# A depthwise convolution on TensorE: four of five taps in one product on four groups of 32 columns

## What was changed

A copy `xq` of the tile is made by 16 transfers a tile: it holds each channel four times, in partition group q shifted by q columns, for one group r of 32 channels at a time. A product with weights of 128 x 32 (`taps`) then adds four taps for 32 channels; four such products fill the four column groups of a block. The fifth tap stays a full product. The last column of tap 3 is missing in the copy and is added by a product of one column. The right edge columns move from GpSimd to VectorE, ScalarE does three of the third pass's gelus some places later, and some small buffers share memory, to make room.

```diff
+        xq = sb("xq", [P, 4, NCH, TT], BF16)
...
+            def quads(k):
+                if k >= 1:
+                    key = ("a", k - 1, 3)
+                    sync.wait_ge(s_full[slot[key][0]], slot[key][1] + 1)
+                    sync.wait_ge(s_halo, k)
+                else:
+                    sync.wait_ge(s_lead, 1)
+                sync.wait_ge(s_cast, k + 1)
+                for q in range(4):
+                    w = TT if q < 3 else TT - 1
+                    for r in range(4):
+                        sync.dma_start(out=xq[32 * q:32 * q + 32, r, :, 0:w],
+                                       in_=xnb[k % 2][32 * r:32 * r + 32, :, q:q + w]).then_inc(s_xq, 16)
...
             for i in range(12, NT):
                 ring_load(i)
+            quads(0)
...
                     mean_spread(k + 2)
+                if k + 1 < NT:
+                    quads(k + 1)
                 if k + 3 < NT:
                     mr_load(k + 3)
...
-            for i in range(40):
-                d = pool.affine_select(
+            for i in range(16):
+                c = SV_CW + 5 * (i // 2) + 3 + i % 2
+                pool.affine_select(
...
             def halo(k):
-                if k + 1 < NT:
-                    pool.wait_ge(s_xn, k + 2)
-                    pool.tensor_copy(out=xnb[k % 2][:, :, TT + 2:TT + 4], in_=ct(xn[(k + 1) % 3])[:, :, 0:2])
...
+                pool.wait_ge(s_xn, k + 1)
+                if k >= 1:
+                    pool.wait_ge(s_ev, 4 * k)
+                pool.tensor_copy(out=xnb[(k + 1) % 2][:, :, 0:2],
+                                 in_=ct(xn[k % 3])[:, :, TT - 2:TT]).then_inc(s_halo, 1)
...
                     keep_u(k + 1, 0)
-                    gelu_pre(k, 2, 1)
                     for j in range(1, 4):
                         gelu_u(k + 1, j)
                     keep_u(k + 1, 1)
-                    gelu_pre(k, 2, 2)
-                    gelu_pre(k, 2, 3)
+                    for j in range(1, 4):
+                        gelu_pre(k, 2, j)
...
+            def right_edge(k):
+                if k >= 2:
+                    dve.wait_ge(s_ev, 4 * (k - 1))
+                if k + 1 < NT:
+                    dve.wait_ge(s_xn, k + 2)
+                    dve.tensor_copy(out=xnb[k % 2][:, :, TT + 2:TT + 4],
+                                    in_=ct(xn[(k + 1) % 3])[:, :, 0:2]).then_inc(s_right, 1)
...
                 if e == 0:
-                    pe.wait_ge(s_halo, k + 1)
-                for t in range(5):
-                    i = pe.matmul(out=o, lhsT=diag[:, e * 5 + t, :], rhs=xnb[k % 2][:, e, t:t + TT],
-                                  start=False, stop=(t == 4))
+                    pe.wait_ge(s_xq, 256 * (k + 1))
+                for r in range(4):
+                    pe.matmul(out=o[32 * r:32 * r + 32, :], lhsT=taps[:, 4 * e + r, :], rhs=xq[:, r, e, :],
+                              start=False, stop=False, skip_group_check=True)
+                if e == 0:
+                    pe.wait_ge(s_right, k + 1)
+                pe.matmul(out=o[:, TT - 1:TT], lhsT=diag[:, 2 * e, :], rhs=xnb[k % 2][:, e, TT + 2:TT + 3],
+                          start=False, stop=False, skip_group_check=True)
+                i = pe.matmul(out=o, lhsT=diag[:, 2 * e + 1, :], rhs=xnb[k % 2][:, e, 4:TT + 4],
+                              start=False, stop=True, skip_group_check=True)
```

More of the change, by code:

```diff
@@ L41 @@
 SV_G3 = 86
-SV = 88
+SV_C4 = 88
+SV = 120
 def build_nc():
@@ L135, in build_nc @@
         w4b = sb("w4b", [P, 2, P], BF16)
-        gw2b = sb("gw2b", [P, 4, 256], BF16)
-        gw3b = sb("gw3b", [P, 2, P], BF16)
-        diag = sb("diag", [P, 40, P], BF16)
+        diag = sb("diag", [P, 16, P], BF16)
+        taps = sb("taps", [P, 32, 32], BF16)
+        fold = sb("fold", [P, 32], F32)
+        xq = sb("xq", [P, 4, NCH, TT], BF16)
         svec = sb("svec_s", [P, SV], F32)
@@ L154, in build_nc @@
         gch2b = sb("gch2b", [P, 2], BF16)
-        bnst = sb("bnst", [P, 4, 2, 6], F32)
-        sd = sb("sd", [P, NB], F32)
         stat = sb("stat", [P, NT, 2, 2], F32)
         mrT = [sb(f"mrT{i}", [P, 32], F32) for i in range(2)]
-        rm = sb("rm", [P, NB], F32)
         rmsum = sb("rmsum", [P, 1], F32)
@@ L185, in build_nc @@
         ring = [xr[0], xr[1], Zb, vs_flat, xn[2]]
+        gw2b = xsum
+        gw3b = h3[0][:, :, 0:P]
+        bnst = kt[0][:, 0:48].rearrange("p (a b c) -> p a b c", a=4, b=2)
+        sd = kt[1][:, 0:NB]
+        rm = kt[1][:, NB:2 * NB]
         z_sb = scanb[:, 0, :]
@@ L198, in by_tile @@
         def by_tile(t):
-            return t[:].rearrange("p (t b) -> p t b", b=2)
+            return t[:, :].rearrange("p (t b) -> p t b", b=2)
         s_small = sem("s_small")
@@ L244, in build_nc @@
         s_halo = sem("s_halo")
+        s_right = sem("s_right")
+        s_xq = sem("s_xq")
+        s_lead = sem("s_lead")
+        s_fold = sem("s_fold")
         s_scan = sem("s_scan")
@@ L374, in _ @@
             pool.wait_ge(s_small, 32)
-            for i in range(40):
-                d = pool.affine_select(
+            for i in range(16):
+                c = SV_CW + 5 * (i // 2) + 3 + i % 2
+                pool.affine_select(
                     out=diag[:, i, :],
-                    in_=svec[:, SV_CW + i:SV_CW + i + 1].broadcast_to([P, P]),
+                    in_=svec[:, c:c + 1].broadcast_to([P, P]),
                     pattern=[[1, P]], compare_op=ALU.is_equal, fill=0.0,
                     base=0, channel_multiplier=-1)
-            d.then_inc(s_diag, 1)
-            def halo(k):
-                if k + 1 < NT:
-                    pool.wait_ge(s_xn, k + 2)
-                    pool.tensor_copy(out=xnb[k % 2][:, :, TT + 2:TT + 4], in_=ct(xn[(k + 1) % 3])[:, :, 0:2])
[L388 to L394, removed]
+            pool.wait_ge(s_id, 2)
+            pool.tensor_add(out=fold[:], in0=ident[:, 0:32], in1=ident[:, 32:64]).then_inc(s_fold, 1)
+            for q in (2, 3):
+                pool.wait_ge(s_fold, q - 1)
+                pool.tensor_add(out=fold[:], in0=fold[:], in1=ident[:, 32 * q:32 * q + 32]).then_inc(s_fold, 1)
+            pool.wait_ge(s_fold, 3)
+            pool.tensor_mul(out=taps[:], in0=fold[:].unsqueeze(1).broadcast_to([P, 32, 32]),
+                            in1=svec[:, SV_C4:SV_C4 + 32].unsqueeze(2).broadcast_to([P, 32, 32])).then_inc(s_diag, 1)
+            pool.memset(xq[:, :, :, TT - 1:TT], 0.0)
+            def halo(k):
+                pool.wait_ge(s_xn, k + 1)
[3 more added lines that the diff above has]
+                                 in_=ct(xn[k % 3])[:, :, TT - 2:TT]).then_inc(s_halo, 1)
             def add_x(k):
@@ L403, in add_residual @@
                 pool.dma_start(out=xr[k % 2][:], in_=xt[k], accum_op=ALU.add).then_inc(s_xa[k % 2], 16)
-            pool.memset(xnb[0][:, :, 0:2], 0.0)
+            pool.memset(xnb[0][:, :, 0:2], 0.0).then_inc(s_lead, 1)
             pool.wait_ge(s_r, 2)
@@ L410, in _ @@
             pool.wait_ge(s_r, 4)
+            pool.wait_ge(s_sh, 4)
             pool.dma_start(out=gw2b[:], in_=g2_h).then_inc(s_g2, 16)
@@ L416, in _ @@
                     add_x(k + 2)
-                if k + 1 < NT:
+                if k + 2 < NT:
                     halo(k + 1)
@@ L460, in keep_u @@
                 bank = filled(("u", k, j))
+                if k == 0:
+                    act.wait_ge(s_fold, 3)
                 if k >= 1:
@@ L681, in normalise @@
                                    in1=MR[:, TT:2 * TT].unsqueeze(1).broadcast_to([P, NCH, TT])).then_inc(s_xn, 1)
+            def right_edge(k):
[5 more added lines that the diff above has]
+                                    in_=ct(xn[(k + 1) % 3])[:, :, 0:2]).then_inc(s_right, 1)
+                else:
+                    dve.memset(xnb[k % 2][:, :, TT + 2:TT + 4], 0.0).then_inc(s_right, 1)
             def pair_sum(k):
@@ L798, in rotate @@
                 dve.tensor_mul(out=ct(Zb), in0=whole(al3), in1=ct(x))
-                dve.wait_ge(s_halo, k + 1)
+                dve.wait_ge(s_halo, min(k + 1, NT - 1))
                 dve.wait_ge(s_cast, k + 1)
@@ L862, in _ @@
             normalise(1)
+            right_edge(0)
             scan(0)
@@ L882, in _ @@
             settle(dve.tensor_mul(out=by_tile(rm), in0=stat[:, :, 0, :], in1=stat[:, :, 1, :]))
-            dve.reduce_sum(out=rmsum[:], in_=rm[:], axis=AX.X)
+            dve.reduce_sum(out=rmsum[:], in_=rm, axis=AX.X)
             dve.wait_ge(s_sv, 1)
@@ L907, in _ @@
                     normalise(k + 2)
+                if k + 1 < NT:
+                    right_edge(k + 1)
                 if k >= 1:
@@ L1017, in attention @@
                     pe.matmul(out=o, lhsT=wtsb[:, c, e * P:(e + 1) * P], rhs=svb[:, c, :],
-                              start=(c == 0), stop=False)
+                              start=(c == 0), stop=False, skip_group_check=True)
                 if e == 0:
-                    pe.wait_ge(s_halo, k + 1)
-                for t in range(5):
```

(5 more changed lines are left out.)

## The program it belongs to

```python
xn = _layernorm(x, axis=-1)                      # x: 8 x 4096 x 1024
# _L0_attn_ref(xn):
s_t = a * s_{t-1} + (1.0 - a) * xn_t             # scan over 4096 steps
y_ret = einsum('tbd,ed->tbe', S, W) + b
y_loc = conv_general_dilated(xc, conv_w, padding=[(2, 2)], feature_group_count=D) + conv_b
s = y_ret + y_loc
# _L0_ffn_ref(xn): out = xn; three times:
#   tf = sigmoid(MLP 1024->1024->512->256->1 of out)
#   out = out + (0.1 + range * (0.7 gf + 0.3 tf - 0.5) * 2) * twist(out)
# gf: the same kind of network on the mean over time
x = x + s * silu(out)
```

## Baseline

| what | value |
|---|---|
| median time | 746.95 us |
| profiled execution: time, span of the slowest core | 747.2 us, 745.6 us |
| PE, DVE, ACT, POOL busy in the span | 629.3, 599.2, 541.3, 69.8 us |
| from 200 to 600 us: PE, DVE, ACT busy, of 400 | 389.06, 352.15, 350.54 us |
| from 200 to 600 us: granted clock of TensorE, busy share of the DMA engines | 1.00, 0.53 |
| convolution, L1022: products, busy | 640, 92.7 us |
| idle time of PE before L984 (second layer), most of it for ScalarE | 24.0 us |
| 32 products of one column at L1086 | 0.99 us |
| idle time of DVE before L722, all but 0.2 us for ScalarE's `tk` | 71.1 us |

### One profiled run, no edit

One profiled execution on the slowest core, in us unless ns is written; L12 is line 12 of the kernel. 1 busy time (PEld: TensorE's weight loads), 2 busy tenths in 40 slices (PEclk: granted clock), 3 DMA queues, 4 the chain that ended last, 5 costly groups with the idle time before them and its releaser, 6 DMA issues.

```text
span 745.6 us, 16025 instructions; the slowest of 8 cores (741.3 to 745.6 us)
## 1 busy us (share of the span) xinstructions
PE 629.3 (84%) x5544; PEld 522.8 (70%) x5544; DVE 599.2 (80%) x884; ACT 541.3 (73%) x1084; POOL 69.8 (9%) x112
## 2 busy tenths in 40 slices
PE   2327565799999999999999999999999999999860
PEld 0215343578888888888888888888888888888740
DVE  1598582379898989898989898888888888887847
ACT  0016512388989898989898989797979797979561
POOL 6000000000202020202020202020202020200000
PEclk9559886799999999999999999999999999999985
DMA  8996992301555555554546454545454545440532
GB/s 143 311 271 201 289 245 81 87 16 46 84 159 82 160 85 157 82 159 86 150 86 155 88 154 88 148 94 148 95 146 96 146 94 142 91 114 9 163 58 113
DMA packets 28238, 95.48 MB, mean 128 GB/s; under 512 B 2304, under 2 KB 16640, under 8 KB 19200
## 3 DMA queue, kind: packets, MB, share of 16 engines
q0 software_dynamic: 4896, 35.13, 27.2%
q1 hardware_dynamic: 23264, 59.33, 24.7%
HBM read 67.68 MB, written 16.81 MB: 113 GB/s over the span
## 4 chain that ended last, share of the span: by engine, by line
DVE 36%; issue 26%; ACT 18%; PE 13%; DMA 5%; DVEq 1%; ACTq 0%; SPq 0%
PE pb L984 9%; ACT h L470 6%; ACT h L448 5%; DMA xr<-x_n 5%; DVE xn L801 5%; DVE bnst L628 3%; DVE pre L734 3%; DVE pre L775 3%; DVE tk L722 3%; ACT h L477 2%; ACT Us L463 2%; DVE Vs L762 2%; PE pb L998 2%; DVE pre L741 2%; DVE Zb L805 1%
## 5 line engine op out<-in xcount | busy, mean ns | idle before, releaser
L984 PE MATMUL pb<-h,w2b 128*128 128x256 bf16 x1536 | 189.1, 276 | 24.0 <-ACT h L470 14.9
L984 PEld LDWEIGHTS pb<-h,w2b 128*128 128x128 bf16 x1536 | 147.0, 99 | 59.6 <-issue 40.1
L1017 PE MATMUL pb<-svb,wtsb 128*128 128x256 bf16 x1024 | 135.7, 277 | 0.0
L1017 PEld LDWEIGHTS pb<-svb,wtsb 128*128 128x128 bf16 x1024 | 100.7, 99 | 14.5 <-issue 1.6
L470 ACT ACTIVATE h<-pre,svec_s 128x256 bf16<-128x256 f32 x256 | 109.6, 513 | 1.3 <-DVE pre L741 0.6
L477 ACT ACTIVATE h<-pb,svec_s 128x256 bf16<-128x256 f32 x192 | 82.3, 495 | 22.0 <-PE pb L984 21.2
L1022 PE MATMUL pb<-xnb,diag 128*128 128x256 bf16 x640 | 92.7, 276 | 0.0
L697 DVE TENSOR_TENSOR_SCAN scanb<-a_s,carry,xn 128x256 f32<-128x256 f32 x128 | 83.9, 728 | 0.1
L722 DVE TENSOR_SCALAR tk<-tk,c1col,c0col 128x256 f32<-128x256 f32 x48 | 19.7, 410 | 71.1 <-ACT tk L488 70.9
L1022 PEld LDWEIGHTS pb<-xnb,diag 128*128 128x128 bf16 x640 | 63.1, 99 | 8.5
L497 ACT ACTIVATE sret<-pb,bsum 128x256 f32<-128x256 f32 x128 | 51.2, 463 | 15.1 <-PE pb L1022 15.1
(11 more groups left out here) (122 smaller groups left out, 889.8 us busy)
## 6 DMA issues: line engine op xcount, KB each, us to landing
xr<-x_t POOLq DMA_DIRECT2D x15, 1024.0 KB, 9.6
y_t<-xr SPq DMA_DIRECT2D x15, 1024.0 KB, 4.1
xn<-MR SPq DMA_DIRECT2D x14, 1024.0 KB, 5.0
xn<-x_t POOLq DMA_DIRECT2D x14, 1024.0 KB, 8.9
xr<-x_n SPq DMA_DIRECT2D x7, 1024.0 KB, 21.4
sret<-w_ret_t SPq DMA_DIRECT2D x4, 1024.0 KB, 29.3
MR<-scr_stats SPq DMA_DIRECT2D x14, 256.0 KB, 7.2
xn<-x_t SPq DMA_DIRECT2D x3, 1024.0 KB, 23.4
```

The lines of the kernel that those rows point to most:

```text
L984: i = pe.matmul(out=bank[:, m * TT:(m + 1) * TT], lhsT=w2b[:, cc, e * P:(e + 1) * P], rhs=h1[c == 0][:, cc, :], start=(cc == 0), stop=(cc ...
L1017: pe.matmul(out=o, lhsT=wtsb[:, c, e * P:(e + 1) * P], rhs=svb[:, c, :], start=(c == 0), stop=False)
```

## Forecast, written ahead of the run

The prediction took TensorE to set the steady-state pace. It summed 747 - 8 (products) + 14 (late start) = 753 us, with nothing for late copies, and expected 754 us, range 733 to 795.

## Timing with the edit

Run time went up by 4.0%.

The changed kernel takes 778.61 us, median of four runs (775.14 to 805.34), against 746.86 us for the kernel before on the same chip. The ratio is 1.0402, 95% interval 1.0382 to 1.0422; the run of 805.34 us was disturbed (one die at a lower clock) and is left out of the ratio. By the ratio the change costs 30 us.

The account below looks back on a forecast made before the run.

Parts of the forecast that it names:

- TensorE sets the pace: Steady-state loop: TensorE is busy for most of each tile's 37.5 us, with short stops for ScalarE, and so limits it.
- 8 of 14 saved microseconds: Convolution over 128 blocks: 14 us saved, part of it falling into growing waits for ScalarE, so 8 us counted.
- The saving per block: Convolution, per channel block: new products near 0.43 us instead of 0.54, 0.11 us saved.
- one product's 0.11: Convolution block: the four taps on 32 columns each run side by side and cost one product, 0.11 us.
- its own row of the column sums: Trace of 32-column sums before the change: sixteen records, 0.055 us each though one alone takes over 0.37 us.
- two changes of form: Convolution block: two switches of TensorE between full and four-column-group products, 0.1 to 0.2 us together.
- It just fits in 21 us, or misses by a few: Loop: each tile's 2 MB copy takes an estimated 12 to 20 us between the tile before leaving the convolution and its need.
- if every copy is late by 3 us, it is about 795: Loop, slow case: every tile's copy lands 3 us late and the kernel takes about 795 us.
- The start: First tile: its copy queues behind input loads, convolution waits until about 125 us, column sums behind it; about 14 us lost.
- The strongest way to the other side: Start and loop: first copy slips in among the loads, later ones are in time, all 14 us gained: 733 us.

## Afterwards

### Why the prediction was right about the direction and wrong about the size

**The main cause.** TensorE waits for the shifted copy of the tile that the new tap products read: at the start once for 20.42 us, in the loop in twelve tiles, for 0.55 to 2.70 us. With all products and all transfers kept but the products reading the tile itself, so that nobody waits for the copy, the kernel took 748.66 us instead of 778.61. With the first tile alone freed of its wait it took 762.84 us. By the ratios of these runs, and of one without any copy (746.02 us), some 17 of the 30 us are the wait at the start, 12 the waits in the loop with the lower clock behind some of them, 2.4 the traffic by itself, and what else changed, the new products above all, brings 1.2 us back; each of the four is known to 1 to 3 us.

**"TensorE sets the pace": the first step that failed.** The prediction took TensorE's share of busy time, 389 of 400 us, for the limit, and counted 8 of 14 saved microseconds. The saving per block was put at 0.11 us and is 0.08. That is near by luck: the four taps cost 0.23 us and not one product's 0.11, though its own row of the column sums, 0.055 us a record, gives 0.22 for four; and two changes of form were put at 0.1 to 0.2 us, where one of 0.08 to 0.09 shows. But even the full saving would have been worth little, since TensorE isn't what a tile waits for. Two runs show it: the new products without any copy took 746.02 us (0.16% less than before), and the kernel before with two of five taps left out, 1.75 us a tile less for TensorE, took 745.19 us (0.14% less). The chain of waits of the kernel before, followed back from the end, says why; here some of its pieces through one tile (start us, us, what):

```profile
412.55 1.23 DVE pre L775
...
418.05 2.19 ACT h L448 x6
...
422.16 0.88 ACT h L477 x2
...
423.78 1.91 PE pb L984 x16
425.69 0.87 PE pb L998 x8
426.56 1.75 PE pb L984 x16
...
428.63 0.48 ACT tk L488
...
430.47 0.74 DVE pre L734 x2
...
439.05 2.30 DVE xn L801
...
449.84 1.23 DVE pre L775
```

It goes from VectorE's input of the third pass (412.55) through ScalarE's gelus, the second and third layer's products and the tanh back to VectorE, and is at the same place 37.29 us later. The convolution's line, L1022, isn't in it, in this tile or in another: TensorE makes its blocks while it would else wait for the others. About a third of this stretch is time in which the view shows no wait, so the chain alone would be an argument; the two runs show it. What is taken from such filling work comes back as idle time. The page of the kernel before had this too, with TensorE (PE) at 13% of the chain and VectorE at 36%, and the prediction passed over it:

```profile
DVE 36%; issue 26%; ACT 18%; PE 13%; DMA 5%; DVEq 1%; ACTq 0%; SPq 0%
```

The Trainium skill's page "Perfetto Trace Analysis", section "Identifying the Most-Contended Engine", says that TensorE's share of matmul busy time is no good measure of how close a kernel is to its peak, and asks for the share of weight loads (and the products' work) instead. The trace agrees: by weight loads TensorE had 336 of 400 us, less than VectorE's 352 and ScalarE's 351, as a window of the kernel before shows (us; busy time and instructions of PE, PEld, DVE, ACT and POOL; granted clock; DMA share; GB/s).

```profile
200.00:600.00 400.00, 389.06 (x3497) 336.24 (x3495) 352.15 (x481) 350.54 (x703) 43.93 (x44) 1.00 0.53 122
```

**"It just fits in 21 us, or misses by a few", and the sum counted it as nothing.** This is the second step that failed, and the dearer one. The copy was put at 12 to 20 us, from its bytes and the size of its pieces, with nothing for the issuing of 16 transfers; in the twelve tiles with a stop the stretch from the end of one tile's blocks to the next tile's first tap product was 20.9 to 23.1 us. The prediction did have the right branch, "if every copy is late by 3 us, it is about 795", but gave it no weight in its sum. The copy has one buffer, so it can only start when the last block of a tile has left, and the next tile's blocks wait for it: a loop of its own. In the changed kernel's chain of waits, from the end of one tile's blocks to the next:

```profile
389.65 0.61 SPq L343
...
398.49 2.35 SPq L343
...
404.81 7.08 DMA xq<-xnb
...
412.03 0.29 PE pb L1071 x4
```

Fifteen issues one behind the other, nine of 0.6 to 0.8 us and six of 1.1 to 2.35 (why those took longer, no run shows), make 15.1 us, and the sixteenth lands 7.08 us after it begins: 22.7 us from the end of the last block (389.31) to the next tile's first tap product (412.03). The blocks of a tile take 16.3 us (373.03 to 389.31), and 16.3 + 21 is the 37.3 us that a tile took before, so each microsecond beyond 21 is lost. In the tile ahead of this one the same stretch took 20.9 us (352.13 to 373.03); TensorE waited 0.60 us there and the tile still took 37.18 us.

**The clock behind a stop.** Behind three of the twelve stops the granted clock fell: behind two of 2.22 and 2.70 us, and one of 1.98 us. Behind the other nine, of 0.55 to 1.98 us, it stayed at 1.00, in windows of about four us from the end of each stop. Here those of the stop of 2.22 us, then of the two stops of 1.98 us, without the fall and with it, the columns being us, busy time and instructions of PE, PEld, DVE, ACT and POOL, granted clock, DMA share and GB/s:

```profile
412.00:416.20 4.20, 4.17 (x29) 2.65 (x30) 3.09 (x5) 0.84 (x2) 0.00 (x0) 0.61 0.89 177
```

```profile
298.30:302.60 4.30, 4.23 (x45) 3.15 (x46) 3.85 (x7) 2.01 (x5) 0.00 (x0) 1.00 0.73 145
...
606.60:611.00 4.40, 4.35 (x30) 2.85 (x31) 3.47 (x5) 0.84 (x2) 0.00 (x0) 0.61 1.02 147
```

The clock of 0.61 is near the lower of its two levels (1.2 of 2.4 GHz), where 200 to 600 us of the kernel before read 1.00. The eight dense products behind the stop of 2.22 us took 1.84 us (413.62 to 415.46) instead of 0.96, and the blocks of that tile 17.8 us instead of 16.3: the tile of 40.55 us is 22.7 and 17.8. So the lower clock added some 1.6 us to each of three tiles, about 5 us of the loop's loss. The length of a stop alone doesn't tell whether the clock falls.

**The start: right, with a path left out.** The prediction had the first convolution wait until about 125 us, behind the input loads, and the start 14 us late. It waited until 126.22, and the loop began 15.15 us later; by the run that frees the first tile alone the start costs 16.7 us. The convolution of the first tile had filled time in which TensorE waited for input loads; its new input stood behind those loads, and the column sums behind it in TensorE's order. Two things the prediction didn't have: the issuing of the 16 transfers took 17.87 us and ran through most of that wait, and ScalarE, which empties the first tile's convolution ahead of a root that VectorE needs, kept VectorE from the last input's statistics until 133.44 us, where they began at 117.13 before. So the last sums would by this order have been late even ahead of the convolution; no run tried that.

**The sum.** The prediction said -8 us for the products, nothing for late copies, +14 for the start: 753 us. Measured: -1.2 for the products and the small moves beside them, +2.4 for the traffic, +12 for late copies, +17 for the start: 30 us. Both failed terms erred towards faster, by 7 and by 14 us, and the start by 3. The direction came right by the start alone: the other two terms said 8 us faster, and with the first tile's wait taken away the kernel was still 13 us slower (762.84 us, ratio 1.0178). The strongest way to the other side, 733 us, was no way at all: without any copy the kernel takes 746.02 us.

### What to carry to other kernels

An engine that is busy for 97% of a loop may be filling time: walk the chain of waits through one period, and if the line to be made faster isn't in it, count nothing for it. The cheapest test is to leave part of that line's work out and see whether the time moves. An input that is newly prepared by transfers, with one buffer, makes a loop of its own, from the last reader to the next first reader; add the readers' time to the transfer's, the issuing of each part included, and compare with the period. Look separately at the first tile, where the transfer queues behind the initial loads, and at what every engine has behind the waiting step in its order. No run here tried a second buffer or fewer transfers.

### What the runs showed of the hardware

Products on four different groups of 32 columns overlap, but not fully: four of 128x32 with 256 columns took 0.23 us to the next start, and one full product takes 0.11, so the group costs two products, neither four nor one; coming into that form costs another 0.08 to 0.09 us. The Trainium skill's page "TensorE: Matmul & The Clock Gate", section "Part 3: Packing small matmuls — row/col tiling", says that such matmuls overlap and that the gain stays below their number (2.38 times for three); here the four replaced full products, 0.43 us, became 0.23, or 1.9 times.

Copies within the on-chip memory in pieces of 512 bytes (a quarter of them 510) took the 16 DMA engines 11.0 us per 2 MB, in pieces of 4 KB 9.2 us, by the times of their packets, a packet being one piece: eight times fewer pieces, from another place, saved 17%. The Trainium skill's page "DMA: Bandwidth & Descriptors", section "Specifications", names 512 bytes as the least size for full rate; below it, it says, the engine reads, modifies and writes. The trace agrees: a packet of 510 bytes took 54.8 ns on average, one of 512 bytes 39.3 (35, 38 and 44 ns in the first, middle and last third of them in each copy). The pieces of 510 bytes are the last of each copy and read three columns further on, so place and shift may have a part. The time to landing hides it: 5.4 us for transfers of such pieces, 6.2 for the others.
